# Attention and top-two experts on one core: the experts' second half ahead of the router, and y_out ahead of the top two

## The edit

The second half (`down`) moves ahead of the router on TensorE. The router writes columns 256 to 263 of the bank of `down`, whose own result takes columns 0 to 255, instead of the bank of `x2T`. The bank of `x2T` is free once ScalarE has copied it; the bank of `down` once both y_out is written and the scores are read. VectorE writes y_out ahead of the scores and the top two.

```diff
-    [("x2T", OUT), ("v3", HEAD), ("router", OUT), ("down", EXP), ("xT", NORM)],
+    [("x2T", OUT), ("v3", HEAD), ("down", EXP), ("router", OUT), ("xT", NORM)],
...
-SAME_BANK = {"router": "x2T"}
+SAME_BANK = {"router": "down"}
...
-    return [piece for slot in SLOTS for piece in slot if piece[1] in parts and piece[0] not in SAME_BANK]
+    wanted = [piece for slot in SLOTS for piece in slot if piece[1] in parts]
+    names = [name for name, _ in wanted]
+    return [(name, part) for name, part in wanted if SAME_BANK.get(name) not in names]
...
+                if EXP in it.parts:
+                    reach(dve, unit_done["down"], b - 2)
+                    if OUT in it.parts:
+                        reach(dve, unit_done["router"], b - 1)
+                    reach(dve, x1_b2_done, b - 2)
+                    reach(dve, stored, times(16, b, -3))
+                    dve.scalar_tensor_tensor(y_out[:, :, :], ps("down")[:, 0:T * D].rearrange("p (t d) -> p t d", t=T),
+                                             1.0 / TOP, x1_b2[:, :, :], ALU.mult, ALU.add).then_inc(y_out_done, 1)
                 if OUT in it.parts:
...
                     reach(dve, unit_done["router"], b - 1)
-                    dve.tensor_tensor(scores[:, :], ps("router")[0:1, 0:E], br_sb[:, :], ALU.add).then_inc(scored, 1)
+                    dve.tensor_tensor(scores[:, :], ps("router")[0:1, L:L + E], br_sb[:, :], ALU.add).then_inc(scored, 1)
...
-                if EXP in it.parts:
-                    reach(dve, unit_done["down"], b - 2)
-                    reach(dve, x1_b2_done, b - 2)
-                    reach(dve, stored, times(16, b, -3))
-                    dve.scalar_tensor_tensor(y_out[:, :, :], ps("down")[:, 0:T * D].rearrange("p (t d) -> p t d", t=T),
-                                             1.0 / TOP, x1_b2[:, :, :], ALU.mult, ALU.add).then_inc(y_out_done, 1)
...
-                        "k": split_done["k"], "down": y_out_done, "wo": x1_done, "x2T": scored,
+                        "k": split_done["k"], "down": y_out_done, "wo": x1_done, "x2T": x2T_copied, "router": scored,
...
+                        if other == "down":
+                            reach(pe, scored, b + (COUNT[OUT] - ago))
...
-                    ps = ps_m[banks["router"]]
+                    ps = ps_m[banks["router"]] if EXP in it.parts else take("router")
                     reach(pe, x2T_copied, b - 1)
-                    pe.matmul(ps[0:1, 0:E], x2T[:, 0:1], wr_sb[:, :], start=True, stop=True
+                    pe.matmul(ps[0:1, L:L + E], x2T[:, 0:1], wr_sb[:, :], start=True, stop=True
```

## The program it belongs to

```python
x = hidden_states                                  # (32, 256, 128)
n = layernorm(x)
q, k = heads(n @ Wq), heads(n @ Wk)                # 16 heads of 16
v = heads(n @ Wv)                                  # 16 heads of 64
A = tril(einsum('bhnf,bhmf->bhnm', taylor(q), taylor(k)))   # taylor: [1, q, q x q / 2] scaled
y = (A @ v) / row_sums(A)
x = x + y @ Wo
m = layernorm(x)
_, idx = top_k(m[:, 0, :] @ Wr + br, 2)            # two of 8 experts, from row 0 of a sequence
h = gelu(einsum('bsd,bkde->bkse', m, W1[idx]) + b1[idx])    # the experts' first half
o = einsum('bkse,bkef->bksf', h, W2[idx]) + b2[idx]         # the experts' second half
out = x + sum(o, axis=k) / 2
```

## Where the time went without the edit

| what | us |
|---|---|
| median of three runs | 724.1 (724.01 to 724.29) |
| the profiled execution, its own time | 724.27 |
| its span in the profile | 722.5 |
| TensorE (PE) busy | 655.7 (91%) |
| VectorE (DVE) busy | 522.4 (72%) |
| ScalarE (ACT) busy | 460.7 (64%) |
| GpSimd (POOL) busy | 363.2 (50%) |
| mean granted clock of TensorE | 0.984 |

### One profiled run, no edit

How to read it: one execution, slowest core, us unless ns; L and a number is a source line. 1 busy time by engine, 2 the same in 40 slices (tenths; PEclk the granted TensorE clock), 3 DMA queues, 4 the chain that set the end, 5 groups by cost and what they waited for, 6 DMA issues and landing times.

```text
span 722.5 us, 18199 instructions
## 1 busy us (share of the span) xinstructions
PE 655.7 (91%) x5952; PEld 430.9 (60%) x5952; DVE 522.4 (72%) x1268; ACT 460.7 (64%) x739; POOL 363.2 (50%) x651
## 2 busy tenths in 40 slices
PE   0589999999999999999999999999999999999864
PEld 0345566666665666666666666665666666656553
DVE  3457877877777777778777877777778777777631
ACT  0567777666677676666766766667676666776410
POOL 1143665555555555555555455555554555655621
PEclk9999999999999999999999999999999999999986
DMA  6336666555655675556666655566666556655330
GB/s 175 110 109 164 159 159 156 147 145 137 142 155 137 152 163 152 135 141 145 149 144 153 163 138 139 142 153 143 150 154 159 139 132 145 159 133 136 75 74 15
DMA packets 119852, 100.78 MB, mean 139 GB/s; under 512 B 17938, under 2 KB 111378, under 8 KB 119826
## 3 DMA queue, kind: packets, MB, share of 16 engines
q1 hardware_dynamic: 119826, 100.44, 56.8%
HBM read 78.39 MB, written 21.50 MB: 138 GB/s over the span
## 4 chain that ended last, share of the span: by engine, by line
PE 67%; ACT 21%; issue 5%; DVE 2%; DMA 2%; SPq 1%; POOL 1%; POOLq 0%; ACTq 0%; DVEq 0%
PE ps_y L795 19%; PE ps_m L851 17%; PE ps_m L808 8%; ACT a_sb L476 7%; ACT v_sb L496 7%; PE ps_m L831 6%; PE ps_m L881 5%; ACT y_sb L484 4%; PE ps_m L872 4%; PE ps_s L775 4%; ACT x2T L550 2%; PE ps_s L778 1%; DMA z_wide<-inverse_sums 1%; SPq L340 1%; PE ps_m L818 1%
## 5 line engine op out<-in xcount | busy, mean ns | idle before, releaser
L413 POOL TENSOR_SCALAR_AFFINE_SELECT a_sb<-a_sb 128x512 f32<-128x512 f32 x256 | 187.0, 731 | 195.9 <-DVE a_sb L617 195.9
L476 ACT ACTIVATE a_sb<-ps_s,t_scale 128x768 f32<-128x768 f32 x256 | 223.9, 908 | 83.8 <-PE ps_s L778 82.7
L617 DVE TENSOR_SCALAR a_sb<-a_sb 128x768 f32<-128x768 f32 x256 | 158.1, 617 | 64.8 <-ACT a_sb L476 64.6
L795 PE MATMUL ps_y<-a_sb,v_sb 128*64 128x256 f32 (+1 forms) x2048 | 196.0, 334 | 0.0
L795 PEld LDWEIGHTS ps_y<-a_sb,v_sb 128*64 128x64 f32 x2048 | 127.6, 137 | 57.9 <-issue 21.1
L851 PE MATMUL ps_m<-wo_sb,y_sb 128*128 128x128 f32 x1024 | 123.6, 279 | 0.4 <-DVE y_sb L654 0.4
L851 PEld LDWEIGHTS ps_m<-wo_sb,y_sb 128*128 128x128 f32 x1024 | 117.6, 192 | 6.2 <-issue 5.3
L484 ACT ACTIVATE y_sb<-ps_y 128x512 f32<-128x512 f32 x128 | 77.7, 607 | 37.4 <-PE ps_y L795 37.4
L654 DVE TENSOR_TENSOR y_sb<-z_wide,y_sb 128x512 f32<-128x512 f32 x128 | 95.2, 786 | 1.9 <-DMA z_wide<-inverse_sums 1.9
L623 DVE TENSOR_TENSOR a_sb<-a_sb 128x512 f32<-128x512 f32 x128 | 87.3, 682 | 0.5 <-POOL a_sb L413 0.5
L496 ACT ACTIVATE v_sb<-ps_m,v_scale 128x512 f32<-128x512 f32 x128 | 83.3, 712 | 4.9 <-PE ps_m L841 4.9
(11 more groups left out here) (67 smaller groups left out, 798.9 us busy)
## 6 DMA issues: line engine op xcount, KB each, us to landing
z_wide<-inverse_sums SPq DMA_DIRECT2D x64, 512.0 KB, 7.0
qk_parts<-qk_parts_sb SPq DMA_DIRECT2D x64, 256.0 KB, 2.3
q_stack<-qk_parts SPq DMA_DIRECT2D x128, 128.0 KB, 2.7
k_stack<-qk_parts SPq DMA_DIRECT2D x128, 128.0 KB, 2.7
x_in<-in_L_attn_hidden_states SPq DMA_DIRECT2D x32, 128.0 KB, 7.0
x_res<-in_L_attn_hidden_states SPq DMA_DIRECT2D x32, 128.0 KB, 6.8
out<-y_out SPq DMA_DIRECT2D x32, 128.0 KB, 2.6
w_sb<-in_L_ffn_W SPq DMA_DIRECT2D x2, 512.0 KB
```

Source lines behind the costliest of these rows:

```text
L413: pool.affine_select(out=blocks, in_=blocks, compare_op=ALU.is_ge, fill=0.0, base=0, pattern=[[0, 2], [0, 2], [1, P]], channel_multiplier= ...
L476: nc.scalar.activation(a_sb[par][:, p, :, P:P + HC], ps_s[p % 2][:, :, 0:HC], ACT.Square, bias=1.0, scale=t_scale[:, 0:1]).then_inc(square ...
L617: dve.tensor_scalar(part, part, 1.0, None, ALU.add).then_inc(one_added[p], 1)
L795: last = pe.matmul(ps_y[i * DV:(i + 1) * DV, p % 2, 0:cols[1] - cols[0]], v_sb[side][:, t, h * DV:(h + 1) * DV], a_sb[side][:, p, i, cols[ ...
```

## Measured

Change in run time: -2.6%.

| | before | changed |
|---|---|---|
| median, us | 724.06 (723.77 to 724.29, 4 runs) | 705.08 (704.51 to 706.76, 4 runs) |
| ratio, 95% interval | | 0.9737 (0.9721 to 0.9753) |
| span in the profile, us | 722.5 | 702.7 |
| TensorE busy, us | 655.7 (91%) | 652.1 (93%) |
| mean granted clock of TensorE | 0.984 | 0.981 |

19.0 us less, 2.6%. Run again later beside the kernel before, the changed kernel took 704.5 us beside 724.91 us of the kernel before: ratio 0.972 (0.9705 to 0.9734).

What follows compares the result with a forecast made beforehand. TensorE, busy 91% of the span, was taken to bound the kernel where the change acts. 30 iterations x 0.61 us = 18.3 us, and 724.1 - 18.3 = 705.8 us; predicted 706.0 us, range 703.5 to 713.0.

Steps and rivals of the forecast that it cites:

- TensorE as the bound, and nothing else ready to take over: Where the change acts, TensorE is the limit, busy 91% of the span; what VectorE pays has to fit in slack.
- 0.61 us less per iteration: On TensorE, from the end of v3 to the transpose of x: 1.73 us falls to 1.12 us.
- 18.3 us in all, from 30 iterations: Whole kernel: some 30 of 32 iterations have both units and TensorE as limit, each saving 0.61 us.
- x2T ready when the router comes: Router on TensorE: comes at about 350.26, x2T ready since 349.88 or earlier, so it waits for nothing.
- The slack of the q projection: Between VectorE's subtraction for xT_lo and the q projection: 0.94 us shrinks to about 0.3.
- The slack of GpSimd's copies: Between the end of GpSimd's copies and the experts' first half: 2.67 us shrinks to about 1.3.
- The way to a slower kernel: Later expert choice delays GpSimd's masks and copies; first half waits 0.7 us each iteration: about 728 us; chance of slower 0.03.

## Looking back

### Why the prediction was right

The main cause of the 19.0 us is the one wait of TensorE that came back in every iteration: the router, a 0.13 us unit, stood still until ScalarE had copied x2T, 19.3 us over 32 waits. The experts' second half, whose inputs were ready, now fills that time. Three runs show it: with the router put ahead of the second half again, and its new bank and VectorE's new order kept, the time went to 730.95 us and the wait to 22.2 us; in that same order, but with the router reading a constant and so without the wait, it took 705.84 us; and with VectorE's old order alone put back it took 704.89 us beside 704.5 us of the changed kernel, so moving y_out has no measurable effect.

Point by point:

- TensorE as the bound, and nothing else ready to take over: right. Within 100 us of the steady stretch it was busy for 96.94 us before and is for 99.91 us after.
- 0.61 us less per iteration (1.73 us to 1.12 us between the end of v3 and the transpose of x): right in kind, a little small. Measured by starts, the stretch fell from 2.11 us to 1.33 us, by 0.78 us. The idle time in a row counts from the modelled end of the matmul before, 0.38 us after its start, although matmuls that need not wait start 0.21 us apart; about 0.16 us of each hole is hidden under that end. The Trainium skill ("Perfetto Trace Analysis", section Identifying the Most-Contended Engine) says that matmul busy time is no good measure of the distance to the limit, because matmuls are pipelined. This trace agrees: the same 5952 matmuls are 655.7 us of busy time before and 652.1 us after.
- 18.3 us in all, from 30 iterations: close, in part by luck. The period of the steady iterations fell from 20.74 us to 20.06 us, so 0.68 us and not 0.78 us. The rest is given back between the transpose of x and the first matmul of the next scores: 0.32 us before, now 0.37 us, and 0.48 us in every second iteration, where the loop turns. The prediction had no term for that. Over the 27 iterations between the router at 100.95 us and that at 642.54 us this makes 18.4 us; the end of the kernel adds 1.4 us, and the spans differ by 19.8 us. The two errors, 30 iterations at 0.61 us against 27 at 0.68 us, nearly cancel, and neither the end of the kernel nor what is given back was in the sum. The forecast of 706.0 us is 0.9 us above the median.
- x2T ready when the router comes: right, but the margin is 0.26 us, not the 0.38 us or more of the forecast, since the second half starts earlier than the idle time had it. With the copy of x2T moved behind that of v3 the kernel took 719.16 us, 14.1 us more.
- The slack of the q projection, forecast to fall from 0.94 us to 0.3 us: it is 0.61 us. The forecast let xT_lo keep its old absolute time. Counted from the last matmul of v3 it came 0.4 us earlier, and so only 0.4 us later against TensorE, which came 0.78 us earlier.
- The slack of GpSimd's copies, forecast to fall from 2.67 us to 1.3 us: it is 2.09 us. This term was mis-sized. The choice did come 1.3 us later against TensorE, but GpSimd began its copies only 1.1 us later, and the four copies up to b_sel took 0.78 us instead of 1.28 us. In the kernel before they began at 352.54, beside two additions of VectorE (352.18 to 353.43); now all but their first 0.05 us falls into a stretch in which VectorE is idle (344.54 to 345.66).
- The way to a slower kernel, a late choice that holds up the first half by 0.7 us per iteration, did not come about in the steady stretch. It is seen only at the end, where fewer units stand between choice and use: 8.4 us of waits for GpSimd's copies instead of 6.8 us.

The 0.1 us in every second iteration come, as far as the traces show, from the turn of the loop in TensorE's own instruction stream. The trace has a record of the loop's branch (0.21 us), two register operations and a semaphore instruction ahead of the next scores, which the views of busy time leave out. In the changed kernel the branch begins at 361.72, together with the router (361.71), and the weights of the scores follow 0.57 us behind it, at 362.29. In the kernel before, the branch began 0.8 us behind the router's start, at 371.45 and so 0.29 us ahead of the transpose, and the scores (372.05) stood 0.60 us behind it with no loss. With the copy of x2T moved behind that of v3 the branch begins at 368.91, 0.09 us behind the transpose, and again the scores' weights follow 0.57 us behind it. The last turn, which leaves the loop, has 0.37 us from the transpose to the scores, as the iterations without a turn. What sets the start of the branch, and what makes the other 0.05 us of every iteration, no run shows, and no run changed the loop.

### What to carry to other kernels

On an engine that is busy for over nine tenths, look for the wait that comes back in every iteration, however short: 0.6 us here was 2.6% of the time. It goes when a unit whose inputs are ready moves between the producer's start and the waiting unit; check then by how much the awaited result precedes its new reader, since 0.26 us of margin is soon used up by a copy that moves. Read what the hole costs by start-to-start times of the engine, not by the idle time in the row, and count only the iterations in which all the units run.

### What the runs showed of the hardware

GpSimd's copies of one shape took different times with different work of VectorE beside them. Over all iterations, first in the kernel before, then in the changed one (groups by line: busy us, mean ns | idle before):

```profile
L424 POOL COPY w_sel<-w_sb 128x128 f32 x64 | 25.2, 394 | 51.7 <-issue 51.7
L425 POOL COPY b_sel<-b_sb 128x1 f32 x64 | 22.3, 349 | 0.2 <-issue 0.2
```

```profile
L426 POOL COPY w_sel<-w_sb 128x128 f32 x64 | 20.4, 318 | 60.7 <-issue 60.7
...
L427 POOL COPY b_sel<-b_sb 128x1 f32 x64 | 13.0, 203 | 0.2 <-issue 0.2
```

These means mix two kinds of copy. In the kernel before, in 27 of the 32 iterations, the first of the two copies of one column (b_sel) took 0.51 us and the second 0.18 us; in the changed kernel 62 of the 64 took 0.18 to 0.19 us. One iteration's start, first before, then in the changed kernel:

```profile
352.18 0.68 DVE L623 TENSOR_TENSOR a_sb<-a_sb 128x512 f32<-128x512 f32 x1
352.54 0.47 POOL L424 COPY w_sel<-w_sb 128x128 f32 x1 [1.40 <-issue]
352.78 0.65 DVE L617 TENSOR_SCALAR a_sb<-a_sb 128x768 f32<-128x768 f32 x1
352.95 0.51 POOL L425 COPY b_sel<-b_sb 128x1 f32 x1
```

```profile
344.72 0.19 POOL L427 COPY b_sel<-b_sb 128x1 f32 x1
...
345.66 0.69 DVE L631 TENSOR_TENSOR qk_parts_sb<-ps_m,qk_parts_sb 128x512 f16<-128x512 f32 x1 [1.12 <-ACT qk_parts_sb L493]
345.79 0.29 POOL L433 COPY w_sel<-w_sb 128x128 f32 x1
```

The first copy of w_sel began beside VectorE's `tensor_tensor` and ended 0.15 us behind its end; the first copy of b_sel began beside the `tensor_scalar` and ended 0.03 us behind its end. The Trainium skill ("SBUF — State Buffer", section Who interferes with whom) says that a VectorE `tensor_tensor` with both inputs in SBUF contends with GpSimd's reads, that a `tensor_scalar` can contend too, and that whichever comes second waits. The trace agrees: both additions read a_sb alone, and the copies that began beside them were the long ones. Beside VectorE's subtraction at 345.66, which reads one operand from PSUM, a copy of w_sel took 0.29 us, as in VectorE's pause. In the changed kernel with VectorE's old order put back, the first copy of w_sel begins 0.04 us behind the start of the `tensor_scalar` and takes 0.66 us. No run here took the contention by itself.
